# Four layer norms turned before they are scaled, and a stretch without keep-warm products, in an eight-core fused perceiver block

## The chip, the cores and the metric

The kernel runs on the 8 cores of one Trainium2 chip. Each core takes one of the two batch elements and computes all of the first five sub-layers for it. In the last two sub-layers it works out only its own 32 of the 128 rows. No core talks to another. The time is device microseconds of the slowest core.

## What is computed

The reference adds six blocks to x (2 x 128 x 512), each on a layer norm of x:

```python
def _layernorm(x, axis=-1, eps=1e-05):
    m = jnp.mean(x, axis=axis, keepdims=True)
    v = jnp.var(x, axis=axis, keepdims=True)
    return (x - m) / jnp.sqrt(v + eps)

x = x + _L0_xattn_ref(_layernorm(x), ctx_768, ...)   # 8 heads over 2048 keys
x = x + _L0_attn_ref(_layernorm(x), ...)             # gated linear attention, a scan
x = x + _L0_ffn_ref(_layernorm(x), ...)              # top-half rows by a gate, attention among them
x = x + _L1_xattn_ref(_layernorm(x), ctx_768, ...)   # one head over 2048 keys
x = x + _L1_attn_ref(_layernorm(x), ...)             # scores dot^2 / (q^2 + k^2 - 2 dot + 1e-6)
x = x + _L1_ffn_ref(_layernorm(x), ...)              # 16 gated experts
```

The norms are counted from 0 here. Norm 0 precedes the first cross attention, norm 1 the linear attention, norm 2 the row selection, norm 3 the second cross attention, norm 4 the distance attention and norm 5 the experts.

## The kernel before, in words

All five engines run programs written out by hand. Each engine executes its instructions in the written order and waits on semaphores, so that order is the whole schedule. On TensorE (PE) nothing can overtake a product that waits. Helpers record most operations: `mm` (L1297) is any product, `turn` (L1322) a transpose by the identity, `copy` (L587) any ScalarE (ACT) copy.

The rows x live in PSUM, added up there in two halves of 256 columns. A norm i of 1 to 5 then goes:

1. `moments(i)` on VectorE (DVE): statistics of each half (L888), then mean and variance (L890).
2. `inverse_root(i)` on ACT: logarithm (L601) and exponential (L602) give `rstd`, one number a row.
3. `normed(i)` on DVE (L896): each half minus its mean, times `rstd`, into `XN`.
4. `turn_norm(i)` on PE: four turns of 128x128, two for each half, into the banks `XT_BANKS[i]`.
5. `take_xt(i)` on ACT: two copies from PSUM to `XT`. The products that follow read `XT` as their stationary or moving side.

`keep_rows` on DVE (L900) copies the rows from PSUM to `X`, for the next sum. For norm 5 the same is done for the core's 32 rows, with `xn_own`, `e_xt` and `x_own`. In norm 4 PE also takes the core's 32 rows out of `XN` by products with `pick`, which DVE copies to `a_xt` (L1212).

While PE waits for a norm it runs `stay_warm(count, bank)`: products of the identity with itself, whose result nobody reads.

```python
            stay_warm(3, 4)
            turn_norm(1)
            pe.wait_ge(wk_done, 1)
            stay_warm(1, 7)
```

Ahead of this PE turns a weight in four parts (`turn_wk`). ACT takes them out by `take_wk(h)`; the first, `take_wk(0)`, must be done before `stay_warm(1, 7)` may run, and the projections of the norm stand behind that.

In the distance attention (norm 4) PE forms `dot_products(0)`, then the squares of the queries (4 products with `quarter`), then `key_squares(0)`, then `dot_products(1)` and `key_squares(1)`. DVE copies the dots (L1231), adds `a_q2` from the query squares (L1242) and adds the distances (L1237). ACT then takes a logarithm with `a_q2` as its bias (L835), and an exponential (L837).

GpSimd (POOL) clears `gprob_t` (L556) behind `xn_ready` 3, which the second half of norm 1 gives, and later splits the context (`cx_lo`, L565).

Of the kernel before, what the change touches and what calls it, by code (L numbers as in the profile page):

```python
# [24 lines left out]
P = 128  # L25
# [48 lines left out]
def perceiver_program(nc, a, out):  # L74
    ctx = ExitStack()
    with ctx:
# [251 lines left out]
        def sem(name):  # L328
# [64 lines left out]
        a_ps = sem("a_ps")  # L393
        (AXT_PS, AQP_PS, AK0_PS, AQ_PS, AK1_PS, ADOT0_PS, AQ2_PS, ADEN0_PS, ADOT1_PS, ADEN1_PS, AV_PS, APT0_PS, APT1_PS,
         AO_PS, AOP0_PS, AOP1_PS) = range(1, 17)
# [181 lines left out]
        def _(act):  # L577
# [10 lines left out]

            def take_xt(i):

                for c in range(2):
                    act.wait_ge(xt_ps, XT_COUNT[i] + c)
                    copy(XT[:, 2 * c:2 * c + 2, :], by_tile(XT_BANKS[i][c], 2)).then_inc(xt_ready, 1)

# [189 lines left out]
            inverse_root(3)  # L784
            take_xt(3)
            act.wait_ge(cbias_in, 32)
# [35 lines left out]
            inverse_root(4)  # L822
            take_xt(4)
# [5 lines left out]
            act.wait_ge(a_dve, AQ2_DONE)  # L829
            for i, pair in enumerate(PAIRS_OF_TILES):  # L830
                act.wait_ge(a_dve, (ADOT0_DONE, ADOT1_DONE)[i])
                act.activation(a_d2[:, pair, :], a_dot[:, pair, :], ACT.Square, scale=-0.5)
                act.wait_ge(aden_done, i + 1)
                for m in (2 * i, 2 * i + 1):
# [22 lines left out]
            inverse_root(5, OWN)  # L857
            for c, bank in enumerate((3, 1)):
                act.wait_ge(xt_ps, 8 + c)
                copy(e_xt[:, 2 * c:2 * c + 2, :], by_tile(bank, 2, OWN)).then_inc(xt_ready, 1)  # L860
            act.wait_ge(e_ps, EGATE_PS)
# [7 lines left out]
        def _(dve):  # L869
# [22 lines left out]

            def normed(i, rows=P, xn=XN):
                dve.wait_ge(norm_rstd, i + 1)
                for c, half in enumerate(HALVES):
                    dve.tensor_scalar(xn[:, half], PS[0:rows, ROW_BANKS[i][c], 0:W], mv[0:rows, 0:1], rstd[0:rows, :],  # L896
                                      ALU.subtract, ALU.mult).then_inc(xn_ready, 1)

            def keep_rows(i, c, rows=P, kept=X):
                dve.tensor_copy(kept[:, HALVES[c]], PS[0:rows, ROW_BANKS[i][c], 0:W]).then_inc(x_done, 1)  # L900

# [119 lines left out]

            moments(1)
            normed(1)
            keep_rows(1, 0)
            keep_rows(1, 1)
            dve.wait_ge(xt_ready, 3)
# [181 lines left out]
            moments(4)  # L1208
            normed(4)
            keep_rows(4, 0)  # L1210
            dve.wait_ge(a_ps, AXT_PS)
            dve.tensor_copy(a_xt[:, :, :], by_tile(6, KD, OWN)).then_inc(a_dve, 1)  # L1212
            keep_rows(4, 1)
            dve.wait_ge(a_ps, AQP_PS)
# [24 lines left out]

            take_dot(0)  # L1240
            dve.wait_ge(a_ps, AQ2_PS)
            dve.tensor_scalar(a_q2[:, :], PS[:, 1, 0:KD], SQ_EPS, None, ALU.add).then_inc(a_dve, 1)  # L1242
            distances(0)
            take_dot(1)
# [25 lines left out]
            moments(5, OWN)  # L1270
            normed(5, OWN, xn_own)
            keep_rows(5, 0, OWN, x_own)
            keep_rows(5, 1, OWN, x_own)
            dve.wait_ge(e_act, EGATE_DONE)
# [20 lines left out]
        def _(pe):  # L1295
# [28 lines left out]
            def turn_first_norm(bank):  # L1324
# [204 lines left out]

            stay_warm(3, 4)  # L1530
            turn_norm(1)
            pe.wait_ge(wk_done, 1)
# [178 lines left out]

            stay_warm(8, 7)
            turn_norm(3)
# [27 lines left out]
            add_keys(3)  # L1741
            stay_warm(1, 4)
            def chunk_scores(j):
# [71 lines left out]
            ins.then_inc(e_ps, 1)  # L1815
            stay_warm(6, 7)
            pe.wait_ge(own_ready, 5)
            for k in range(KD):
                pe.wait_ge(xn_ready, 8 + k // 2)
                ins = mm(PS[:, 6, tile(k, OWN)], XN[:, tile(k)], pick[:, :], True, True)  # L1820
# [35 lines left out]

            dot_products(0, 7)
            pe.wait_ge(a_act, AQM2_DONE)
# [4 lines left out]
            key_squares(0, 2)  # L1863
            dot_products(1, 0)
# [27 lines left out]
            pe.wait_ge(awo_in, 16)  # L1892
            stay_warm(3, 3)
            pe.wait_ge(aot_act, HPT // 2)
# [10 lines left out]

            stay_warm(8, 2)
            for c, bank in ((0, 3), (1, 1)):
                pe.wait_ge(xn_ready, 10 + c)
                for k in range(2):
                    ins = turn(PS[:, bank, tile(k, OWN)], xn_own[:, tile(2 * c + k)])  # L1910
                ins.then_inc(xt_ps, 1)
# [68 lines left out]
```

## Time and profile before

| | |
|---|---|
| median of 3 runs | 253.17 us (253.09 to 253.32) |
| the profiled execution's own time | 253.17 us |
| its span, slowest core (core 6) | 251.3 us |
| spans of the 8 cores | 250.0 to 251.3 us |
| PE busy (share of the span) | 239.9 us (95%) |
| DVE, ACT, POOL busy | 131.8, 119.0, 33.0 us |
| granted TensorE clock, all cores | 1.0 |

The time of an execution is the span of its slowest core and some 1.9 us around it. Busy time says which engine works much; the chain that ended last says which engine is waited for at each moment. All durations below are of core 6.

### The profile page before, as it was taken

The page shows a single profiled execution, that of the slowest core. Times are in us where ns is not written, and L with a number is a line of the kernel's source. Part 1 is how long each engine was busy: PE and PEld are TensorE (multiplying, and loading weights), DVE is VectorE, ACT ScalarE, POOL GpSimd, SP SyncE. Part 2 cuts the span into 40 slices and gives each one's busy share as a digit, 9 for nine tenths or more (in the row PEclk, how much of TensorE's full clock was granted, in tenths as well). Part 3 has the DMA queues.
Part 4 walks back from the last instruction along what each step waited for, and adds up shares of the span by engine and source line. Part 5 has one row for each costly group of instructions (what it writes and reads, how often), then busy time and mean ns, then how long its engine had stood idle before and what let it go on. Part 6 is the DMA issues. An engine that isn't in the chain of part 4 may idle for free.

```text
span 251.3 us, 4490 instructions; the slowest of 8 cores (250.0 to 251.3 us)
## 1 busy us (share of the span) xinstructions
PE 239.9 (95%) x1807; PEld 194.6 (77%) x1807; DVE 131.8 (52%) x274; ACT 119.0 (47%) x276; POOL 33.0 (13%) x41
## 2 busy tenths in 40 slices
PE   7999999999999999999999997899999998998996
PEld 7878889888888788888787886765698897793652
DVE  0579264647055777667824586616302562547532
ACT  2177456355253667777534547843432332236210
POOL 1000700000000000000650500087312000200000
PEclk9999999999999999999999999999999999999999
DMA  6996500000000400298597975360069689999500
GB/s 157 282 289 91 198 0 3 3 0 0 3 0 0 167 3 0 97 282 269 202 287 227 311 188 158 93 200 3 0 106 317 217 235 274 252 256 284 202 4 10
DMA packets 24036, 35.58 MB, mean 142 GB/s; under 512 B 4208, under 2 KB 10432, under 8 KB 24016
## 3 DMA queue, kind: packets, MB, share of 16 engines
q1 hardware_dynamic: 23872, 35.04, 48.0%
q8 instruction: 14, 0.23, 0.4%
q10 hardware_dynamic: 144, 0.26, 0.3%
q14 instruction: 6, 0.05, 0.1%
HBM read 35.24 MB, written 0.07 MB: 140 GB/s over the span
## 4 chain that ended last, share of the span: by engine, by line
PE 83%; DVE 9%; ACT 4%; issue 2%; POOL 0%; DVEq 0%; ACTq 0%; POOLq 0%
PE PS L1297 69%; PE PS L1322 11%; PE PS L1918 3%; DVE bn L888 2%; DVE negmax L940 1%; DVE XN L896 1%; DVE negmax L943 1%; ACT rstd L601 0%; DVE mv L890 0%; ACT probs L638 0%; DVE xn_own L896 0%; DVE a_p L1248 0%; DVE a_p L1249 0%; ACT rstd L602 0%; DVE a_nmax L1251 0%
## 5 line engine op out<-in xcount | busy, mean ns | idle before, releaser
L904 DVE TENSOR_TENSOR kst<-PS,kst 64x512 fp32r<-64x512 f32 x32 | 22.0, 689 | 23.4 <-ACT kst L587 22.8
L587 ACT ACTIVATE kst<-PS 64x512 fp32r<-64x512 f32 x32 | 19.0, 594 | 13.1 <-PE PS L1297 12.6
L638 ACT ACTIVATE probs<-PS,negmax 128x512 f32<-128x512 f32 x32 | 21.6, 687 | 5.8 <-DVE negmax L943 5.8
L940 DVE TENSOR_REDUCE negmax<-PS 128x1 f32<-128x1024 f32 x16 | 19.2, 1219 | 2.0 <-PE PS L1297 2.0
L1297 PE MATMUL PS<-wkv_hi,ct_hi 128*128 128x512 f32 x48 | 19.1, 397 | 0.0
L1297 PE MATMUL PS<-wkv_lo,ct_hi 128*128 128x512 f32 x48 | 18.7, 390 | 0.0
L1297 PE MATMUL PS<-wkv_hi,ct_lo 128*128 128x512 f32 x48 | 18.7, 390 | 0.0
L1297 PE MATMUL PS<-ident 128*128 128x128 f32 x116 | 17.2, 303 | 1.6 <-POOL ident L520 1.6
L1322 PE MATMUL PS<-ident,probs 128*128 128x128 f32 x128 | 18.2, 274 | 0.4 <-ACT probs L638 0.3
L1322 PEld LDWEIGHTS PS<-ident,probs 128*128 128x128 f32 x128 | 15.2, 140 | 4.1 <-ACT probs L638 1.3
L1297 PE MATMUL PS<-ct_hi,wkv_hi 128*128 128x512 f32 x48 | 18.0, 396 | 0.3 <-DVE wkv_lo L904 0.2
L1297 PE MATMUL PS<-ct_lo,wkv_hi 128*128 128x512 f32 x48 | 17.9, 394 | 0.0
L1297 PEld LDWEIGHTS PS<-ident 128*128 128x128 f32 x116 | 15.9, 216 | 2.4 <-POOL ident L520 1.6
L1297 PE MATMUL PS<-ct_hi,wkv_lo 128*128 128x512 f32 x48 | 17.7, 390 | 0.0
L565 POOL TENSOR_TENSOR cx_lo<-cx,cx_hi 128x1536 fp32r<-128x1536 f32 x4 | 13.7, 3433 | 27.6 <-DVE f_gate L1111 22.0
L587 ACT ACTIVATE vx<-PS 128x512 f32<-128x512 f32 x14 | 8.4, 602 | 15.7 <-PE PS L1297 15.7
L950 DVE COPY probs_t<-PS 128x512 f32<-128x512 f32 x16 | 10.9, 688 | 9.2 <-PE PS L1322 9.2
L1297 PE MATMUL PS<-probs_t,vx 128*64 128x128 f32 x256 | 15.7, 276 | 0.0
L1297 PEld LDWEIGHTS PS<-probs_t,vx 128*64 128x64 f32 x256 | 13.8, 137 | 1.4 <-issue 1.3
L1297 PE MATMUL PS<-kst,q_hi 128*128 128x512 f32 x32 | 14.3, 447 | 0.4 <-ACT probs L638 0.4
L551 POOL CAST gwv_hi<-gwv 128x512 fp32r<-128x512 f32 x4 | 2.5, 617 | 89.7 <-DMA gwo<-in_L_attn_Wo 89.7
L587 ACT ACTIVATE probs_t<-PS 128x512 f32<-128x512 f32 x16 | 9.5, 602 | 8.1 <-PE PS L1322 8.1
(323 smaller groups left out, 482.6 us busy)
## 6 DMA issues: line engine op xcount, KB each, us to landing
e_val<-in_L_ffn_values SPq DMA_DIRECT2D x4, 1024.0 KB, 13.1
cx<-in_ctx SPq DMA_DIRECT2D x2, 1536.0 KB, 11.2
ctx_in<-in_ctx SPq DMA_DIRECT2D x3, 768.0 KB, 7.0
wq_x<-in_L_xattn_Wq SPq DMA_DIRECT2D x1, 1024.0 KB, 13.3
wo_x<-in_L_xattn_Wo SPq DMA_DIRECT2D x1, 1024.0 KB, 5.0
gwv<-in_L_attn_Wv SPq DMA_DIRECT2D x1, 1024.0 KB, 5.1
gwg<-in_L_attn_Wg SPq DMA_DIRECT2D x1, 1024.0 KB, 12.1
gwo<-in_L_attn_Wo SPq DMA_DIRECT2D x1, 1024.0 KB, 14.3
```

The source lines that it names most:

```text
L565: pool.tensor_tensor(cx_lo[:, here, :], cx[:, here, :], cx_hi[:, here, :].bitcast(F32), ALU.subtract).then_inc(cxlo_done, 1)
L587: return act.activation(out_ap, in_ap, ACT.Copy, scale=scale)
L638: act.activation(probs[:, j, :], PS[:, j, :], ACT.Exp, bias=negmax[:, n:n + 1], accum_out=sums[:, n, j:j + 1]).then_inc(exp_done, 1)
L888: ins = dve.bn_stats(bn[0:rows, c, :], PS[0:rows, ROW_BANKS[i][c], 0:W])
L896: dve.tensor_scalar(xn[:, half], PS[0:rows, ROW_BANKS[i][c], 0:W], mv[0:rows, 0:1], rstd[0:rows, :], ALU.subtract, ALU.mult).then_inc(xn_r ...
L904: return dve.tensor_tensor(out_ap, full, high.bitcast(F32), ALU.subtract)
L940: ins = dve.tensor_reduce(negmax2[:, n, i:i + 1], PS[:, 2 * i:2 * i + 2, :], AX.XY, ALU.max, negate=True)
L943: dve.tensor_tensor(negmax[:, n:n + 1], negmax2[:, n, 0:1], negmax2[:, n, 1:2], ALU.min).then_inc(max_done, 1)
L950: dve.tensor_copy(probs_t[n % 3][:, j, :], PS[:, TURN_BANKS[(NCH * n + j) % len(TURN_BANKS)], :]).then_inc(pt_dve, 1)
L1297: return pe.matmul(bank_ap, lhsT, rhs, start=first, stop=last)
L1322: return pe.transpose(out_ap, in_ap, ident[0:n, 0:n])
L1918: ins = pe.matmul(PS[tile(g, OWN), bank, 0:width], lhsT(g, k), rhs(g, k), start=k == 0, stop=k == slices - 1)
```

## The change

Two things are changed, and one order.

**The norms 1, 3, 4 and 5.** DVE now only subtracts the mean (`centred`), which needs no `rstd`. PE turns these centred rows. Beside that `turn_root(i)` on PE, ahead of the turns, turns `rstd` (broadcast along a row) into a row of inverse deviations in PSUM. ACT copies it to `rstd_row` (`take_root_row`), and DVE multiplies the turned halves by it from PSUM into `XT` (`scaled_xt`). The second pair of turns waits until ACT has read the row, since both share a bank. `keep_rows` moves from DVE to ACT. In norm 4 the product with `pick` also gives the 32 columns of the row that `a_xt` needs. Norms 0 and 2 stay as they are.

**Keep-warm products.** From norm 2 on all are gone: `stay_warm(7, 0)` and `(4, 7)` in norm 2, `(8, 7)` in norm 3, `(1, 4)` ahead of the scores, `(6, 7)` in norm 4, `(3, 3)` ahead of the output projection, `(8, 2)` in norm 5. Those of the start and of norm 1 stay.

**Distance attention.** `key_squares(0)` goes ahead of the query squares on PE, `distances(0)` ahead of `a_q2` on DVE, and ACT waits for `a_q2` later.

```diff
+            def take_root_row(i):
+                act.wait_ge(rb_ps, ROOT_COUNT[i])
+                copy(rstd_row[:, 0:root_width(i)], root_in_psum(i)).then_inc(rb_done, 1)
+
+            def keep_rows(i, rows=P, kept=X):
+                for c, half in enumerate(HALVES):
+                    act.wait_ge(xn_ready, 2 * i + c)
+                    copy(kept[:, half], PS[0:rows, ROW_BANKS[i][c], 0:W]).then_inc(x_done, 1)
...
             inverse_root(1)
+            take_root_row(1)
             take_wk(0, WK_BANKS[0])
-            take_xt(1)
+            keep_rows(1)
             take_wk(1, WK_BANKS[1])
...
+            def centred(i, rows=P, xn=XN):
+                for c, half in enumerate(HALVES):
+                    dve.tensor_scalar(xn[:, half], PS[0:rows, ROW_BANKS[i][c], 0:W], mv[0:rows, 0:1], None, ALU.subtract
+                                      ).then_inc(xn_ready, 1)
+
+            def scaled_xt(i):
+
+                dve.wait_ge(rb_done, ROOT_COUNT[i])
+                for c in range(2):
+                    dve.wait_ge(xt_ps, XT_COUNT[i] + c)
+                    dve.tensor_tensor(XT[:, 2 * c:2 * c + 2, :], by_tile(XT_BANKS[i][c], 2),
+                                      rstd_row[:, 0:P].unsqueeze(1).to_broadcast([P, 2, P]), ALU.mult).then_inc(xt_ready, 1)
...
             moments(3)
-            normed(3)
-            keep_rows(3, 0)
-            keep_rows(3, 1)
+            centred(3)
+            scaled_xt(3)
...
+            def turn_root(i):
+
+                rows = OWN if i == 5 else P
+                pe.wait_ge(norm_rstd, i + 1)
+                roots = rstd[0:rows, 0:1].to_broadcast([rows, P])
+                ins = turn(root_in_psum(i)[:, 0:rows], roots)
+                if i == 4:
+                    ins = mm(root_in_psum(i)[:, P:P + OWN], roots, pick[:, :], True, True)
+                ins.then_inc(rb_ps, 1)
+
             def turn_norm(i):
                 for c in range(2):
                     pe.wait_ge(xn_ready, 2 * i + c)
+                    if c == 1:
+                        pe.wait_ge(rb_done, ROOT_COUNT[i])
...
             stay_warm(3, 4)
+            turn_root(1)
             turn_norm(1)
...
-            stay_warm(7, 0)
             pe.wait_ge(gsel_done, 1)
             turn(PS[:, 0, 0:P], gsel[:, 0:1].to_broadcast([P, P])).then_inc(grow_ps, 1)
-            stay_warm(4, 7)
...
-            stay_warm(8, 7)
+            turn_root(3)
             turn_norm(3)
```

PE around norm 3, before. The rows of `f_y` give the last sum of the rows, `ident` alone is `stay_warm`, `XN` the turned halves, `cw_q` the first weight behind the norm:

```order
L1297 MATMUL PS<-fw_o,f_ot 64x256 x8
L1297 MATMUL PS<-X,ident 128x256
L1297 MATMUL PS<-f_y,f_selt 128x256 x2
L1297 MATMUL PS<-ident 128x128 x8
L1322 MATMUL PS<-ident,XN 128x128 x4
L1297 MATMUL PS<-XT,cw_q 128x128 x8
```

The same place in the changed kernel:

```order
L1325 MATMUL PS<-fw_o,f_ot 64x256 x8
L1325 MATMUL PS<-X,ident 128x256
L1325 MATMUL PS<-f_y,f_selt 128x256 x2
L1350 MATMUL PS<-ident,rstd 128x128
L1350 MATMUL PS<-ident,XN 128x128 x4
L1325 MATMUL PS<-XT,cw_q 128x128 x8
```

The eight keep-warm products are gone, and the turn of the root stands in their place, ahead of the turned halves.

ACT around norm 1, before. The first two rows give `rstd`; `cw_kt` are the parts of the turned weight (`take_wk`):

```order
L601 ACTIVATE rstd<-mv,ln_eps 128x1
L602 ACTIVATE rstd<-rstd 128x1
L587 ACTIVATE cw_kt<-PS 128x384
L587 ACTIVATE XT<-PS 128x256 x2
L587 ACTIVATE cw_kt<-PS 128x384
L587 ACTIVATE g1t<-PS 16x128
L587 ACTIVATE cw_kt<-PS 128x384 x2
```

In the changed kernel:

```order
L615 ACTIVATE rstd<-mv,ln_eps 128x1
L616 ACTIVATE rstd<-rstd 128x1
L598 ACTIVATE rstd_row<-PS 128x128
L598 ACTIVATE cw_kt<-PS 128x384
L598 ACTIVATE X<-PS 128x256 x2
L598 ACTIVATE cw_kt<-PS 128x384
L598 ACTIVATE g1t<-PS 16x128
L598 ACTIVATE cw_kt<-PS 128x384 x2
```

The copy of the root row, which waits for PE, has come ahead of the first part of the weight.

PE in the distance attention, before (`quarter` are the squares of the queries, `a_k_205,head_sum` those of the keys):

```order
L1297 MATMUL PS<-a_kt,a_qm 128x128 x2
L1297 MATMUL PS<-quarter,a_qm_207 128x1 x4
L1297 MATMUL PS<-a_k_205,head_sum 128x256
L1297 MATMUL PS<-a_kt,a_qm 128x128 x2
L1297 MATMUL PS<-a_k_205,head_sum 128x256
L1297 MATMUL PS<-aw_v,XT 128x512 x4
```

In the changed kernel:

```order
L1325 MATMUL PS<-a_kt,a_qm 128x128 x2
L1325 MATMUL PS<-a_k_206,head_sum 128x256
L1325 MATMUL PS<-quarter,a_qm_208 128x1 x4
L1325 MATMUL PS<-a_kt,a_qm 128x128 x2
L1325 MATMUL PS<-a_k_206,head_sum 128x256
L1325 MATMUL PS<-aw_v,XT 128x512 x4
```

The first product of the key squares has passed the four of the query squares.

## Rows read from the trace of the kernel before

**Rows 1.** The page, chain that ended last: shares of the span by engine.
```profile
PE 83%; DVE 9%; ACT 4%; issue 2%; POOL 0%; DVEq 0%; ACTq 0%; POOLq 0%
```

**Rows 2.** Timeline of norm 3: start us, us, what, idle before and releaser.
```profile
179.99 0.21 DVE L890 BATCH_NORM_AGGREGATE mv<-bn 128x2 f32<-128x12 f32 x1
...
180.56 0.20 ACT L602 ACTIVATE rstd<-rstd 128x1 f32<-128x1 f32 x1
180.87 0.99 DVE L896 TENSOR_SCALAR XN<-PS,mv,rstd 128x256 f32<-128x256 f32 x2 [0.67 <-ACT rstd L602]
...
182.44 1.86 PEld L1297 LDWEIGHTS PS<-XT,cw_q 128*128 128x128 f32 x16 [0.32 <-issue]
```

**Rows 3.** Chain that ended last through norm 2: start us, us, what.
```profile
155.46 4.24 PE PS L1297 x18
...
161.84 0.21 ACT gsel L756
...
162.10 0.34 PE PS L1322
...
162.56 0.36 DVE f_junk L1104 x2
...
163.62 1.16 PE PS L1297 x8
```

**Rows 4.** Timeline: an ACT copy of 128x128 out of PSUM.
```profile
210.83 0.54 ACT L587 ACTIVATE c_ot<-PS 128x128 f32<-128x128 f32 x2 [2.29 <-PE PS L1322]
```

**Rows 5.** Timeline of DVE, 170 to 179 us.
```profile
170.01 0.42 DVE L1122 TENSOR_TENSOR f_p<-PS,f_max 128x256 f32<-128x256 f32 x1
```

**Rows 6.** Timeline of POOL, 163 to 176 us.
```profile
163.98 10.23 POOL L565 TENSOR_TENSOR cx_lo<-cx,cx_hi 128x1536 fp32r<-128x1536 f32 x3 [22.02 <-DVE f_gate L1111]
```

**Rows 7.** Timeline of norm 1.
```profile
136.27 0.75 PEld L1297 LDWEIGHTS PS<-ident 128*128 128x128 f32 x6
...
136.47 0.47 ACT L587 ACTIVATE cw_kt<-PS 128x384 f32<-128x384 f32 x1
...
137.79 1.80 POOL L556 MEMSET gprob_t<- 128x2048 f32 x1 [8.81 <-DVE XN L896]
137.89 0.30 PEld L1297 LDWEIGHTS PS<-ident 128*128 128x128 f32 x2
...
138.31 0.77 PEld L1297 LDWEIGHTS PS<-XT,wg 128*16 128x16 f32 x8
...
138.61 1.26 DVE L1027 CAST xt_hi<-XT 128x512 fp32r<-128x512 f32 x1 [0.28 <-ACT XT L587]
```

**Rows 8.** Timeline of norm 4.
```profile
215.26 0.20 ACT L602 ACTIVATE rstd<-rstd 128x1 f32<-128x1 f32 x1
...
216.23 0.97 PEld L1297 LDWEIGHTS PS<-pick,XN 128*128 128x128 f32 x8 [0.35 <-issue]
```

**Rows 9.** Timeline of the distance attention.
```profile
223.69 0.97 PEld L1297 LDWEIGHTS PS<-quarter,a_qm 128*128 128x128 f32 x8
...
224.58 0.30 PEld L1297 LDWEIGHTS PS<-a_k,head_sum 128*128 128x128 f32 x2
...
224.79 0.16 DVE L1242 TENSOR_SCALAR a_q<-PS 128x4 f32<-128x4 f32 x1 [0.36 <-PE PS L1297]
...
225.86 0.70 ACT L835 ACTIVATE a_inv<-a_inv,a_q 128x128 f32<-128x128 f32 x2 [0.45 <-DVE a_inv L1237]
```

**Rows 10.** Timeline of norm 5.
```profile
237.50 0.20 ACT L602 ACTIVATE rstd<-rstd 32x1 f32<-32x1 f32 x1
...
238.74 0.22 ACT L587 ACTIVATE e_xt<-PS 128x64 f32<-128x64 f32 x1 [1.03 <-PE PS L1322]
...
239.08 0.62 PEld L1918 LDWEIGHTS PS<-e_key,e_xt 128*32 128x32 f32 x16
```

**Rows 11.** Timeline of PE on core 3, from the start.
```profile
1.57 4.81 PE L1297 MATMUL PS<-ident 128*128 128x128 f32 x28 [1.57 <-POOL ident L520]
```

**Rows 12.** Timeline of PE on core 7, from the start.
```profile
1.57 6.23 PE L1297 MATMUL PS<-ident 128*128 128x128 f32 x28 [1.57 <-POOL ident L520]
```

**Rows 13.** A stretch of PE on core 6: us, PE busy (x), granted clock, DMA share, GB/s.
```profile
3.00:4.00 1.00, 1.00 (x7) 1.00 1.09 367
```

More of the change, by code:

```diff
@@ L57 @@
 XT_COUNT = {1: 2, 3: 4, 4: 6}
+ROOT_COUNT = {1: HEAD_PAIRS + 1, 3: HEAD_PAIRS + 2, 4: HEAD_PAIRS + 3, 5: HEAD_PAIRS + 4}
 WEIGHED_BANKS = (4, 3)
@@ L105, in perceiver_program @@
         ot_x = keep("ot_x", [P, KD, P])
+        rstd_row = at("rstd_row", ot_x_at, [P, P + OWN])
         ident = keep("ident", [P, P])
@@ L310, in tile_cols, with root_width, root_in_psum @@
             return slice(d * P, (d + 1) * P)
+        def root_width(i):
+            return {4: P + OWN, 5: OWN}.get(i, P)
+        def root_in_psum(i):
+            if i == 5:
+                return PS[:, 1, 2 * P:2 * P + OWN]
+            return PS[:, XT_BANKS[i][1], 2 * P:2 * P + root_width(i)]
         def scan_slot(h):
@@ L393, in perceiver_program @@
         a_ps = sem("a_ps")
-        (AXT_PS, AQP_PS, AK0_PS, AQ_PS, AK1_PS, ADOT0_PS, AQ2_PS, ADEN0_PS, ADOT1_PS, ADEN1_PS, AV_PS, APT0_PS, APT1_PS,
+        (AXT_PS, AQP_PS, AK0_PS, AQ_PS, AK1_PS, ADOT0_PS, ADEN0_PS, AQ2_PS, ADOT1_PS, ADEN1_PS, AV_PS, APT0_PS, APT1_PS,
          AO_PS, AOP0_PS, AOP1_PS) = range(1, 17)
@@ L587, in copy @@
                 return act.activation(out_ap, in_ap, ACT.Copy, scale=scale)
[L589 to L593, printed above, removed]
+            def take_root_row(i):
[5 more added lines that the diff above has]
+                    copy(kept[:, half], PS[0:rows, ROW_BANKS[i][c], 0:W]).then_inc(x_done, 1)
             def lay_rows(i, c, count):
@@ L784, in _ @@
             inverse_root(3)
-            take_xt(3)
+            take_root_row(3)
+            keep_rows(3)
             act.wait_ge(cbias_in, 32)
@@ L822, in _ @@
             inverse_root(4)
-            take_xt(4)
+            take_root_row(4)
+            keep_rows(4)
             act.wait_ge(a_dve, AQM_DONE)
@@ L833, in _ @@
                 act.wait_ge(aden_done, i + 1)
+                act.wait_ge(a_dve, AQ2_DONE)
                 for m in (2 * i, 2 * i + 1):
@@ L857, in _ @@
             inverse_root(5, OWN)
-            for c, bank in enumerate((3, 1)):
-                act.wait_ge(xt_ps, 8 + c)
-                copy(e_xt[:, 2 * c:2 * c + 2, :], by_tile(bank, 2, OWN)).then_inc(xt_ready, 1)
+            take_root_row(5)
+            keep_rows(5, OWN, x_own)
             act.wait_ge(e_ps, EGATE_PS)
@@ L891, in moments, with normed @@
                 dve.wait_ge(norm_var, i + 1)
-            def normed(i, rows=P, xn=XN):
+            def normed(i):
                 dve.wait_ge(norm_rstd, i + 1)
                 for c, half in enumerate(HALVES):
[L896 to L900, printed above, removed]
+                    dve.tensor_scalar(XN[:, half], PS[:, ROW_BANKS[i][c], 0:W], mv[:, 0:1], rstd[:, :], ALU.subtract,
+                                      ALU.mult).then_inc(xn_ready, 1)
+            def centred(i, rows=P, xn=XN):
[8 more added lines that the diff above has]
+                                      rstd_row[:, 0:P].unsqueeze(1).to_broadcast([P, 2, P]), ALU.mult).then_inc(xt_ready, 1)
             def low(out_ap, full, high):
@@ L1022, in _ @@
             moments(1)
-            normed(1)
-            keep_rows(1, 0)
-            keep_rows(1, 1)
+            centred(1)
+            scaled_xt(1)
             dve.wait_ge(xt_ready, 3)
@@ L1208, in _ @@
             moments(4)
-            normed(4)
-            keep_rows(4, 0)
+            centred(4)
+            dve.wait_ge(rb_done, ROOT_COUNT[4])
             dve.wait_ge(a_ps, AXT_PS)
-            dve.tensor_copy(a_xt[:, :, :], by_tile(6, KD, OWN)).then_inc(a_dve, 1)
-            keep_rows(4, 1)
+            dve.tensor_tensor(a_xt[:, :, :], by_tile(6, KD, OWN),
+                              rstd_row[:, P:P + OWN].unsqueeze(1).to_broadcast([P, KD, OWN]), ALU.mult).then_inc(a_dve, 1)
+            scaled_xt(4)
             dve.wait_ge(a_ps, AQP_PS)
@@ L1240, in _ @@
             take_dot(0)
+            distances(0)
             dve.wait_ge(a_ps, AQ2_PS)
             dve.tensor_scalar(a_q2[:, :], PS[:, 1, 0:KD], SQ_EPS, None, ALU.add).then_inc(a_dve, 1)
-            distances(0)
             take_dot(1)
@@ L1270, in _ @@
             moments(5, OWN)
-            normed(5, OWN, xn_own)
-            keep_rows(5, 0, OWN, x_own)
-            keep_rows(5, 1, OWN, x_own)
+            centred(5, OWN, xn_own)
+            dve.wait_ge(rb_done, ROOT_COUNT[5])
+            for c, bank in enumerate((3, 1)):
+                dve.wait_ge(xt_ps, 8 + c)
+                dve.tensor_tensor(e_xt[:, 2 * c:2 * c + 2, :], by_tile(bank, 2, OWN),
+                                  rstd_row[:, 0:OWN].unsqueeze(1).to_broadcast([P, 2, OWN]), ALU.mult).then_inc(xt_ready, 1)
             dve.wait_ge(e_act, EGATE_DONE)
@@ L1741, in _ @@
             add_keys(3)
-            stay_warm(1, 4)
             def chunk_scores(j):
@@ L1815, in _ @@
             ins.then_inc(e_ps, 1)
-            stay_warm(6, 7)
             pe.wait_ge(own_ready, 5)
+            turn_root(4)
             for k in range(KD):
@@ L1857, in _ @@
             dot_products(0, 7)
+            key_squares(0, 2)
             pe.wait_ge(a_act, AQM2_DONE)
@@ L1862, in _ @@
             ins.then_inc(a_ps, 1)
-            key_squares(0, 2)
             dot_products(1, 0)
@@ L1892, in _ @@
             pe.wait_ge(awo_in, 16)
-            stay_warm(3, 3)
             pe.wait_ge(aot_act, HPT // 2)
@@ L1903, in _ @@
             mm(PS[0:OWN, ROW_BANKS[5][1], 0:W], fold[:, :], a_op[:, HALVES[1]], False, True).then_inc(rows_ps, 1)
-            stay_warm(8, 2)
+            turn_root(5)
             for c, bank in ((0, 3), (1, 1)):
                 pe.wait_ge(xn_ready, 10 + c)
+                if c == 1:
+                    pe.wait_ge(rb_done, ROOT_COUNT[5])
                 for k in range(2):
```

1 line of the change is left out of this document (removed).

## The prediction

> **What bounds the kernel now.** I read the page first, then the chain that ended last, then timelines of the places that the change touches. The chain gives TensorE 83% of the span [rows 1]. The remainder stands mostly between the sub-layers. There PE waits while a norm goes from VectorE to ScalarE and back. Granted clock is 1.0 throughout, and DMA ends no wait in the chain after the start. So two things can move the time: the length of the hand-overs around a norm, and the speed of PE behind them. Removing PE work counts only where PE has nothing to wait for.
>
> In norm 3 the reader sees such a hand-over. Mean and variance are there at 180.20 and the inverse deviation at 180.76. Only then VectorE normalises (two halves, 0.99 us). PE turns them, ScalarE copies them out, and PE loads the first weight at 182.44 [rows 2]. That is 1.68 us from the end of the exponential.
>
> **Norms 3, 4 and 5: the new path.** Centring needs no root, so its 0.99 us begin beside the logarithm and the exponential. They end about 181.2, and the turns follow. The root itself now goes through four hands. From the end of the exponential:
>
> - to the start of a turn on PE 0.05 us, and from there to its reader 0.46 us. The existing turn of `gsel`, also one broadcast column, shows both: ScalarE ends at 162.05, PE starts at 162.10, VectorE at 162.56 [rows 3];
> - the ScalarE copy of 128x128 takes half of 0.54 us, 0.27 us [rows 4];
> - ScalarE to VectorE 0.11 us, as from 180.76 to 180.87 [rows 2];
> - the multiplication of 128x256, one input from PSUM and one broadcast, 0.42 us as `f_p` [rows 5]. It ran while POOL was at work [rows 6], as it will be in norm 3;
> - VectorE to PE about 0.10 us, an estimate by the other hops.
>
> The sum is 1.41 us, so PE begins at 182.17 where it began at 182.44. That is 0.27 us gained. The 0.46 us contain a VectorE start that waits for two semaphores, and a turn seldom takes so long to reach its reader, so the gain could be 0.4 us. I take 0.32 us. The second half arrives while PE works on the first: eight of the sixteen loads of [rows 2] last 0.93 us, and a turn, a hop and a multiplication take about as long.
>
> In norm 4 the products with `pick` come first on the path. They load from 216.23, waiting for the normalised half [rows 8]. Centred rows are there by then. They have to wait only for PE to finish the root's turn and its product, three loads of 0.12 us (0.97 us for eight) from 215.51. So they start at about 215.87, and the gain is 0.36 us. I take 0.35 us. The multiplied copy `a_xt` replaces a plain copy of as many columns. I cost it at nothing; if it is dearer, `aw_q` waits for the difference.
>
> In norm 5 everything is 32 columns wide. Copy and multiplication fall to about 0.22 us each, the price of a 64-column copy [rows 10]. By the sum above PE would start at 237.70 + 1.16 = 238.86 instead of 239.08, a gain of 0.22 us. With a shorter turn of 32 rows it could be 0.45 us. I take 0.35 us.
>
> **Norm 1: the other sign.** Here PE is not free when the root arrives. The three keep-warm products that stay load until 137.02 [rows 7], and only then can the root turn. Its reader starts at 137.48, and the root row is copied at 137.75. Behind it on ScalarE stands the first part of the turned weight, which in the present kernel runs at 136.47, right behind the exponential. It takes 0.47 us and ends at 138.22. PE waits for it before the last keep-warm product, which runs at 137.89 now. That would become about 138.35, and with its two loads the product with `wg` starts at 138.58 instead of 138.31. I take a loss of 0.25 us. Bounds: a gain of 0.1 us if the turn slips in earlier, a loss of 0.5 us if the copies of the rows, also behind it on ScalarE now, make `g1t` late.
>
> POOL's clearing of `gprob_t` waits for the second half of norm 1 and lasts 1.80 us. It will start about 0.6 us earlier, as centring need not wait for the root, and so right over the multiplications. In this trace it covers a conversion of 512 columns from SBUF, which takes 1.26 us and ends 0.28 us behind the clearing [rows 7]. `f_p`, which reads PSUM and one SBUF tensor, shows no such delay with POOL busy [rows 5, 6], and so I add nothing. If the conversion's row held for the multiplications too, the sum would be 0.9 us worse; that is the third rival. The Trainium skill (SBUF — State Buffer, Who interferes with whom) says that VectorE and GpSimd exclude each other at one pair of ports when VectorE runs a two-port form or has both inputs in SBUF; by it the conversion is blocked, the multiplication, with one input in PSUM, is not, and the sum stays as it is.
>
> **Distance attention.** Today the logarithm at 225.86 waits for the distances, which come behind the query squares on PE [rows 9]. The reordered kernel has the key product ready earlier, and the query squares become the later input. Their loads move from 223.69 by the 0.30 us of the key product, to 223.99. `a_q2` follows 1.10 us after (223.69 to 224.79) and lasts 0.16 us, so the logarithm could start at 225.30. The key squares themselves are not ready at once, which costs part of it. Between 0.2 and 0.5 us I take 0.32 us. The second half follows on ScalarE, in order, by the same amount.
>
> **The products removed.** They stand in waits. In norm 2 PE waits for `gsel` until 162.10 and for the selection until 163.62, with or without them [rows 3]. In norms 3 to 5 their place in the queue would have held up the root's turn, so taking them out is part of the gains above. I cost them at nothing while the clock holds. The rows moved from VectorE to ScalarE (two copies each) fill time in which ScalarE waits; without that cover they would delay the first result that ScalarE takes out in each stage.
>
> **The sum.** -0.32 - 0.35 - 0.35 - 0.32 + 0.25 = -1.09 us. The profiled execution took 253.17 us, which is the median too. The forecast is **252.1 us**. The errors of the five terms make it 251.4 to 252.8.
>
> **Rivals.**
>
> *The clock falls behind norm 2.* PE's last product of the output projection ends at 159.70, and the selection starts at 163.62 [rows 3]. In between it would run a single turn. This is the longest near-idle stretch that the change makes; those of norms 3 to 5 are about half as long. The start of the trace prices it: 28 passes of 128 columns took 4.81 us on core 3 and 6.23 us on core 7 [rows 11, 12], while 28 at the rate of 1.86 us for sixteen [rows 2] take 3.26 us. So PE was at about half speed there, 1.2 instead of 2.4 GHz, after having done nothing. The granted clock says 1.00 even then [rows 13], so it would not betray the fall; durations would. One fall costs 1.6 to 3.0 us where PE is the bound, as it is behind the selection, and any one of eight cores can be the slowest. That gives 253.7 to 255.1 us, less what other waits hide: 254.2. From 1.6 us on the path it decides the sign. For it: the length of the gap, and the different luck of the cores at the start. Against it: a turn stands in the middle, and the changed stretches of norms 3 to 5 are short. The Trainium skill (TensorE: Matmul & The Clock Gate, Part 1: The HAM clock gate) says that the throttled state is the default, and that a pause brings it back until work has been sustained again; by that rule this rival is the outcome. Chance 0.25.
>
> *The chain of hands is as long as the old one.* If each hop costs 0.1 us more than read here, norms 3 to 5 gain nothing, the distance attention pays for norm 1, and the time is 253.1 us. Against it: each hop has a row. Chance 0.07.
>
> *POOL blocks the multiplications of norm 1.* They would wait for the clearing, which would last until about 138.9. `wg` would start at 139.4 instead of 138.58, 0.8 to 0.9 us later than forecast: 253.0 us. Only the conversion speaks for it. Chance 0.05.
>
> **Chances and range.** The forecast has 0.63. About 0.2% (0.5 us) is what a measurement of this kernel can tell from no change. The forecast lies beyond it, the second and third rivals within, and of the clock's 0.25 some 0.19 is slower and 0.06 within. So faster 0.63, same 0.18, slower 0.19. The range goes from 251.4 to 254.2, the middle of the clock's case.
>
> **What would show it.** In the changed profile: `cw_q` loading 1.4 us after the exponential of norm 3 ends instead of 1.7; the `pick` products 0.4 instead of 0.8; `e_key` 1.0 instead of 1.4; `wg` 2.3 us behind the start of the keep-warm products of norm 1 instead of 2.0; the logarithm of the distances about 0.3 us earlier against the first dots. Products of 128x256 behind norm 2 spaced as now mean that the clock held. The prediction is wrong if on some core they are spaced twice as far, or if ScalarE's root row waits for anything but PE.

## The result: 256.3 us, slower than before, and the profile after

The changed kernel takes 256.3 us (median of four runs, 256.16 to 256.73). The kernel before took 253.2 us beside it (253.09 to 253.32). The ratio is 1.0128, with a 95% interval of 1.0115 to 1.014. The forecast was 252.1 us and the range 251.4 to 254.2; both missed. Of the rivals the first one names the cause, but at 254.2 us it was too small by 2.1 us.

In some executions, whatever the kernel, the cores of one die or of both show a lower granted clock and the time is some per cent longer; times, medians and counts below leave these executions out, which keeps one or two of five or six for each of the first four experiments.

The profiled execution took 256.35 us, on core 3 with a span of 254.3 us. First three of the eight cores: span, and the mean granted clock of TensorE.

```profile
core 0: 253.8 us, clock 0.980
...
core 3: 254.3 us, clock 0.980
...
core 5: 251.3 us, clock 0.986
```

Every core now shows a mean granted clock below 1: 0.980 on the slowest two, 0 and 3, and 0.986 or 0.987 on the other six. The page's row of granted clock in 40 slices shows where on core 3, and its chain by engine answers to [rows 1].

```profile
PEclk9999999999999999999999999869999999999979
...
PE 85%; DVE 8%; ACT 3%; issue 2%; POOL 0%; ACTq 0%; POOLq 0%; DVEq 0%
```

Two dips stand there, one at about 165 us and one at about 243 us, and PE has more of the chain than before, although it was given less to do. The stretches of core 3 make this exact. Behind them stands one stretch each of cores 4 and 6 (columns: us; busy time and count of PE, PEld (PE's weight loads), DVE, ACT and POOL; granted clock, DMA share, GB/s; the rows of cores 4 and 6 are of PE alone).

```profile
159.80:162.90 3.10, 0.32 (x1) 0.13 (x1) 2.56 (x7) 2.00 (x9) 0.00 (x0) 1.00 0.59 161
162.90:169.73 6.83, 6.01 (x27) 4.08 (x29) 1.44 (x7) 2.09 (x4) 5.66 (x2) 0.50 0.72 196
169.73:180.00 10.27, 9.94 (x106) 5.77 (x104) 4.28 (x13) 3.60 (x10) 4.58 (x2) 1.00 0.01 2
...
241.40:244.80 3.40, 3.40 (x68) 2.26 (x64) 0.77 (x3) 0.17 (x1) 0.00 (x0) 0.50 0.02 5
...
core 4: us, PE busy (x), PEclk, DMA share, GB/s
...
183.60:187.00 3.40, 3.40 (x18) 0.50 0.45 51
...
core 6: us, PE busy (x), PEclk, DMA share, GB/s
...
218.90:222.30 3.40, 3.40 (x18) 0.51 0.97 237
```

In norm 2 PE runs one product of 0.32 us in 3.1 us, and then works at half the clock, 1.2 instead of 2.4 GHz, until 169.73. I call such a stretch at half the clock a fall. Core 3 falls again behind norm 5, at 241.4. Core 4 falls at norm 3 instead and core 6 in norm 4. In this execution each of the eight cores falls once behind norm 2 and once more: cores 4, 5, 7 at norm 3, cores 1, 6 in norm 4, cores 0, 2, 3 behind norm 5. The gaps ahead are of the same length on all of them, so which gap costs a core its clock differs from core to core.

The timeline of core 3 shows the gaps and the new paths: norm 1, a wait of PE ahead of norm 2 that both kernels have, then norms 2, 3, 4, the distances and norm 5.

```profile
136.14 0.75 PEld L1325 LDWEIGHTS PS<-ident 128*128 128x128 f32 x6
...
136.81 0.14 PEld L1350 LDWEIGHTS PS<-ident,rstd 128*128 128x128 f32 x1
136.84 1.80 POOL L567 MEMSET gprob_t<- 128x2048 f32 x1 [8.00 <-DVE XN L917]
...
137.22 0.28 ACT L598 ACTIVATE rstd_row<-PS 128x128 f32<-128x128 f32 x1 [0.79 <-PE PS L1350]
137.40 0.49 ACT L598 ACTIVATE cw_kt<-PS 128x384 f32<-128x384 f32 x1
137.53 0.98 DVE L925 TENSOR_TENSOR XT<-PS,rstd_row 128x256 f32<-128x256 f32 x2 [0.81 <-ACT rstd_row L598]
...
138.09 0.42 DVE L925 TENSOR_TENSOR XT<-PS,rstd_row 128x256 f32<-128x256 f32 x1
...
138.35 0.22 PEld L1325 LDWEIGHTS PS<-XT,wg 128*16 128x16 f32 x3
...
138.55 0.43 DVE L1052 CAST xt_hi<-XT 128x512 fp32r<-128x512 f32 x1
...
155.54 0.67 PE L1325 MATMUL PS<-gsq,head_sum 128*128 128x256 f32 x2 [1.10 <-ACT grs L745]
...
162.19 0.32 PE L1350 MATMUL PS<-ident,gsel 128*128 128x128 f32 x1 [2.42 <-DVE XN L912]
...
163.72 0.80 PE L1325 MATMUL PS<-f_sel,XN 128*128 128x128 f32 x2 [1.20 <-DVE f_sel L1133]
...
183.44 0.20 ACT L616 ACTIVATE rstd<-rstd 128x1 f32<-128x1 f32 x1
...
183.70 0.32 PE L1350 MATMUL PS<-ident,rstd 128*128 128x128 f32 x1 [1.66 <-ACT rstd L616]
...
184.06 0.28 ACT L598 ACTIVATE rstd_row<-PS 128x128 f32<-128x128 f32 x1 [0.41 <-PE PS L1350]
...
184.37 0.98 DVE L925 TENSOR_TENSOR XT<-PS,rstd_row 128x256 f32<-128x256 f32 x2 [0.38 <-ACT rstd_row L598]
...
184.91 0.41 PEld L1325 LDWEIGHTS PS<-XT,cw_q 128*128 128x128 f32 x3 [0.26 <-issue]
...
217.71 0.20 ACT L616 ACTIVATE rstd<-rstd 128x1 f32<-128x1 f32 x1
...
218.06 0.30 PE L1350 MATMUL PS<-ident,rstd 128*128 128x128 f32 x1 [1.07 <-ACT rstd L616]
...
218.31 0.97 PEld L1325 LDWEIGHTS PS<-pick,XN 128*128 128x128 f32 x8
...
226.26 1.08 PEld L1325 LDWEIGHTS PS<-quarter,a_qm 128*128 128x128 f32 x8
...
227.72 0.69 ACT L852 ACTIVATE a_inv<-a_inv,a_q 128x128 f32<-128x128 f32 x2 [0.70 <-DVE a_q L1268]
...
239.36 0.20 ACT L616 ACTIVATE rstd<-rstd 32x1 f32<-32x1 f32 x1
...
239.62 0.24 PE L1350 MATMUL PS<-ident,rstd 32*128 32x32 f32 x1 [1.30 <-ACT rstd L616]
...
240.46 0.19 PEld L1957 LDWEIGHTS PS<-e_key,e_xt 128*32 128x32 f32 x8
```

Read the number in square brackets on the PE rows: 2.42 and 1.20 us of idle in norm 2, 1.66 in norm 3, 1.07 in norm 4, 1.30 in norm 5. In the kernel before, PE sat idle for 0.86 and 0.31 us in norm 2 and for 0.32 us at most in norms 3 to 5; keep-warm products filled the rest:

```profile
162.10 0.32 PE L1322 MATMUL PS<-ident,gsel 128*128 128x128 f32 x1 [0.86 <-ACT gsel L756]
...
163.62 0.60 PE L1297 MATMUL PS<-f_sel,XN 128*128 128x128 f32 x3 [0.31 <-DVE f_sel L1108]
...
181.47 0.89 PE L1322 MATMUL PS<-ident,XN 128*128 128x128 f32 x4 [0.32 <-DVE XN L896]
```

To see what each part is worth I cut every core's trace at the first instruction of twelve places: the first `bn_stats` of each norm, and PE's first load of `wg`, `f_sel`, `cw_q`, `aw_q`, of the first dot product, of the turn of the probabilities, and of `e_key`. In these two traces a stage on cores at full clock repeats within 0.1 us, mostly within 0.03, so a fall stands out. The stage that the table leaves out, from the turn of the probabilities to norm 5, takes 5.77 us in both.

| stage | before, us | after, full clock | after, with a fall |
|---|---|---|---|
| norm 1 to `wg` | 3.48 | 3.65 | |
| `wg` to norm 2 | 20.54 | 20.60 | |
| norm 2 to `f_sel` | 4.77 | 4.77 | |
| `f_sel` to norm 3 | 15.57 | none | 16.9 to 17.1 on six cores, 18.4 on two |
| norm 3 to `cw_q` | 3.25 | 2.83 | |
| `cw_q` to norm 4 | 31.36 | 31.34 | 32.6 on three cores |
| norm 4 to `aw_q` | 3.96 | 3.66 | |
| `aw_q` to first dot | 5.49 | 5.49 | 7.10 on two cores |
| first dot to turn of the probabilities | 7.05 | 6.77 | |
| norm 5 to `e_key` | 3.02 | 2.54 | |
| `e_key` to end | 12.18 | 12.18 | 13.8 on three cores |

The restructured parts gain 0.42 + 0.30 + 0.28 + 0.48 = 1.48 us and lose 0.17 + 0.06 = 0.23, 1.25 us in all. On core 3 the two falls cost 2.79 + 1.64 = 4.43 us (18.36 and 13.82 us against 15.57 and 12.18). Between the slowest cores of the two traces the stages add up to +3.15 us, the earlier arrival at norm 1 takes 0.13 off, and the time outside the span adds 0.16: 3.18 us, the difference of 256.35 and 253.17.

### The profile page after: what moved, and what is told of

Its sections match the earlier page's. It is cut to its first block, busy times and chain, and to the rows that moved or that the text cites. A ratio compares the mean times of both kernels' runs of the same rounds, so it can differ in the third digit from the quotient of the medians.

```text
span 254.3 us, 4364 instructions; the slowest of 8 cores (251.3 to 254.3 us)
## 1 busy us (share of the span) xinstructions
PE 236.3 (93%) x1739; PEld 188.9 (74%) x1739; DVE 130.6 (51%) x274; ACT 119.5 (47%) x280; POOL 32.5 (13%) x41
## 4 chain that ended last, share of the span: by engine, by line
PE 85%; DVE 8%; ACT 3%; issue 2%; POOL 0%; ACTq 0%; POOLq 0%; DVEq 0%
PE PS L1325 70%; PE PS L1350 11%; PE PS L1957 4%; DVE negmax L966 1%; DVE bn L904 1%; DVE negmax L969 0%; ACT probs L652 0%; DVE XN L912 0%; ACT rstd L615 0%; DVE a_p L1274 0%; DVE mv L906 0%; DVE a_nmax L1276 0%; DVE a_p L1273 0%; ACT rstd_row L598 0%; ACT c_p L812 0%
## 5 line engine op out<-in xcount | busy, mean ns | idle before, releaser
L1325 PEld LDWEIGHTS PS<-probs_t,vx 128*64 128x64 f32 x256 | 13.8, 137 | 1.4 <-issue 1.3
L1325 PE MATMUL PS<-kst,q_lo 128*128 128x512 f32 x32 | 12.6, 393 | 0.0
L598 ACT ACTIVATE ct_hi<-PS 128x512 fp32r<-128x512 f32 x12 | 6.5, 599 | 9.3 <-PE PS L1350 9.3
```

Of the source, the lines that this page charges most:

```text
L598: return act.activation(out_ap, in_ap, ACT.Copy, scale=scale)
L1325: return pe.matmul(bank_ap, lhsT, rhs, start=first, stop=last)
```

## Experiments

Theory A, when the experiments began: the restructuring gains 1.25 us, and the missing keep-warm products cost more, each gap being a cause of its own. Theory B: the falls come from the new order of the norm. Theory C: the gap in norm 2 is the one cause, and the later falls follow on it.

**e1_before_bare: the kernel before without the products.**

```diff
-            stay_warm(7, 0)
...
-            stay_warm(4, 7)
...
-            stay_warm(8, 7)
...
-            stay_warm(1, 4)
...
-            stay_warm(6, 7)
...
-            stay_warm(3, 3)
...
-            stay_warm(8, 2)
```

> The kernel before with one edit: its keep-warm products from norm 2 to the output are gone (norm 2: 7 and 4, norm 3: 8 and 1, norm 4: 6, output of the distances: 3, norm 5: 8); norms and distances as before. Theory A (the removed products held the clock, nothing else of the change costs): every core falls to half speed behind norm 2 and once more in norm 3, 4 or 5, as in the changed kernel, whose cores lost 1.55 or 2.80 us to the first fall and 1.3 to 1.6 us to the second: 253.2 + 2.8 + 1.6 = 257.6 us, and not under 256.0. Theory B (the falls come from the new norm's order, with its shorter bursts on TensorE, not from the missing products): 253.2 us, granted clock 1.00 throughout.

Measured: 260.6 us in both executions. Theory B is out: with the old order of the norms the clock falls too. A has the direction and misses the size by 3 us: all eight cores fall behind norm 2, in norm 3 and behind norm 5, and cores 4 and 7 in norm 4 as well. Stretches of core 7, PE alone:

```profile
163.30:180.00 16.70, 16.37 (x141) 0.90 0.28 104
...
183.60:216.00 32.40, 31.29 (x179) 0.95 0.76 233
...
219.00:226.00 7.00, 7.00 (x34) 0.53 0.95 268
...
241.00:250.00 9.00, 6.91 (x98) 0.81 0.01 3
```

Each of these stretches, behind norms 2, 3, 4 and 5, has a clock below 1. The old norm leaves longer gaps, since nothing can be turned before the root is there: 2.31 us in norm 3, 1.72 in norm 4, 1.94 in norm 5. So taking away the products costs the old kernel 7.4 us (253.2 to 260.6), more than the new one, as the next run shows.

**e2_after_warm: the changed kernel with the products.** Norm 2 gets its 7 and 4 back, the single one and the three theirs, and ahead of each root's turn stand as many as end before the root arrives.

```diff
+            stay_warm(7, 7)
             turn_root(3)
...
+            stay_warm(4, 7)
             pe.wait_ge(own_ready, 5)
             turn_root(4)
...
+            stay_warm(6, 2)
             turn_root(5)
```

> The changed kernel with keep-warm products put back, as many as before where nothing waits behind them (norm 2: 7 and 4, then 1 and 3), and sized to end before the root arrives ahead of the root's turn (norm 3: 7, norm 4: 4, norm 5: 6). Theory A (the four norms and the reordered distances gain what their stages show in the changed kernel, -0.42 -0.30 -0.48 -0.28 +0.17 +0.07 = -1.24 us, and the clock holds again): 251.9 us, granted clock 1.00. Rival (the stages look short only because they start at another phase, or the products in front delay the root's turn): 252.6 to 253.2 us.

Measured: 252.05 and 252.71 us. Six cores of the profiled execution, all with a granted clock of 1.00, have spans of 248.8 to 250.1 us (250.0 to 251.3 in the kernel before). On these cores the stages are those of the table but for norm 5, 2.70 for 2.54 us: with six products ahead of the root's turn the stage is 0.16 us longer. By the stages the restructuring is worth 1.25 - 0.16 = 1.09 us here, by the two times 0.5 to 1.1 us. Putting the products back takes 3.6 to 4.3 us off the changed kernel (256.3).

**e3_after_n2_warm and e4_after_n345_warm: which gap.** Only norm 2 has its products back in the first (shown here), everything but norm 2 in the second.

```diff
+            stay_warm(7, 0)
             pe.wait_ge(gsel_done, 1)
             turn(PS[:, 0, 0:P], gsel[:, 0:1].to_broadcast([P, P])).then_inc(grow_ps, 1)
+            stay_warm(4, 7)
```

> The changed kernel with the keep-warm products of norm 2 alone put back (7 ahead of the turn of gsel, 4 behind it). Theory A (each near-idle gap is a cause of its own): the first fall is gone, the second one of norms 3 to 5 stays at 1.3 to 1.6 us: 251.9 + 1.6 = 253.5 us. Theory C (one cause, norm 2; the later falls only follow on the first): no fall at all, 251.9 us.

> The changed kernel with keep-warm products in norms 3, 4, 5 and the output of the distances put back (7, 1, 4, 3, 6), none in norm 2. Theory A: the fall behind norm 2 stays, 2.8 us on the slowest core (1.55 us on those that are lucky), and no other comes: 251.9 + 2.8 = 254.7 us. Theory C (later falls follow on the first, whatever stands in norms 3 to 5): a second fall somewhere behind, about 256.3 us.

Measured: 254.47 us for e3, in one execution. Two cores of its list:

```profile
core 3: 250.7 us, clock 0.993
...
core 5: 252.7 us, clock 0.986
```

No core falls behind norm 2 (15.57 us to norm 3 on all eight), and yet each falls later, five once and three twice, which gives 0.993 and 0.986. Theory C is out. The slowest core has two falls, so the time is 1 us over what one would give. For e4, 255.07 us in the profiled execution and 256.11 in another: in the profiled one all eight fall behind norm 2, by 1.5 us on four cores and by 2.8 to 3.0 on the other four (a long fall), and none falls later. In the other, cores 2 and 3 have a mean granted clock of 0.975, lower than one long fall gives (0.987), and no trace of it was kept. By the two profiles the gaps of norms 3 to 5 and that of norm 2 are separate causes.

**e6_n2_first_gap and e7_n2_second_gap: the two halves of norm 2.** The products of norms 3 to 5 are there. In e6 only the 7 ahead of the turn of `gsel` are back, in e7 only the 4 behind it.

> All keep-warm products put back (7, 1, 4, 3, 5 in norms 3 to 5) but the 4 between the turn of gsel and the selection in norm 2; the 7 ahead of the turn are there. TensorE then has 1.2 us with nothing to do ahead of the turn (as always) and 1.4 us behind it. Theory (the fall needs the long stretch before the turn): no fall, 251.9 us. Rival (any of the two gaps is enough): 1.5 to 2.9 us behind norm 2 on some cores, 253.4 to 254.8 us.

> All keep-warm products put back but the 7 ahead of the turn of gsel in norm 2; the 4 behind it are there. TensorE has 2.4 us with nothing to do ahead of the turn. Theory: this stretch is the one that drops the clock, though perhaps not on every core: 253.4 to 254.8 us, a fall behind norm 2 on at least four cores. Rival (only both gaps together drop it): 251.9 us.

Measured: e6 253.48 us (ratio to the kernel before 1.0009, interval 1.0000 to 1.0019), e7 253.21 us (0.9995, interval 0.9981 to 1.0008). My theory for e6 fell and that for e7 held, though e7's time lies 0.2 us under its range: either half alone is enough to drop the clock, on 50 of 80 cores in ten executions of e6 and on 61 of 80 in ten of e7. The waits left in e6 measure 0.86 and 1.20 us, not the 1.2 and 1.4 us of the expectation. The profile of e6 has cores of both kinds, core 3 first and then core 0 (columns as in the other rows of PE alone):

```profile
159.40:162.70 3.30, 1.25 (x10) 1.00 0.71 258
162.70:163.40 0.70, 0.69 (x6) 1.00 1.04 401
163.40:166.80 3.40, 3.39 (x31) 1.00 0.54 207
...
160.10:163.40 3.30, 1.26 (x10) 1.00 0.64 135
163.40:164.10 0.70, 0.68 (x6) 0.97 1.19 313
164.10:167.50 3.40, 3.40 (x18) 0.50 0.90 263
```

Both cores ran ten products in the 3.3 us ahead, 1.25 and 1.26 us of work. Core 3 keeps its clock and gets through 31 products in 3.4 us; core 0 loses it and gets through 18. The work ahead does not tell them apart; the last section says what does.

**e9_no_n3, e10_no_n4, e11_no_n5, e12_no_small: one place at a time.** All start from the kernel of e5_best_norm1, below, which has no fall, and take away the products of norm 3, of norm 4, of norm 5, and the 1 and the 3 elsewhere.

> The kernel of e5_best_norm1 without its 7 keep-warm products in norm 3; all others stay. TensorE then runs one turn between the rows into norm 3 and the turns of the centred rows. Theory (a gap of about 1.7 us ahead of one turn drops the clock on some cores, as on three of eight in e3_after_n2_warm, and costs 1.25 us there, the slowest core with them): 252.8 us, the stage from norm 3 to norm 4 longer on some cores and at 2.83 + 31.36 us on the others. Rival (the fall in e3_after_n2_warm needed the state that an emptier kernel leaves): 251.5 us, no fall.

> The kernel of e5_best_norm1 without its 4 keep-warm products in norm 4; all others stay. Theory: a fall in norm 4 on some cores (three of eight in e3_after_n2_warm), 1.6 us each, between aw_q and the first dot product: 253.1 us, or 251.5 us in executions in which no core has it. Rival (the gap, about 1 us ahead of the root's turn, is short enough): no fall on any core, 251.5 us.

> The kernel of e5_best_norm1 without its 5 keep-warm products in norm 5; all others stay. Theory: a fall behind norm 5 on some cores (five of eight in e3_after_n2_warm), 1.6 us each, in the last stage: 253.1 us. Rival: no fall, 251.5 us.

> The kernel of e5_best_norm1 without the 1 keep-warm product ahead of the chunk scores and the 3 ahead of the distances' output; norms 2 to 5 keep theirs. Theory (the waits there are short and stand between long products): 251.5 us, no fall, no change. Rival: one fall on some cores, 1.3 to 1.6 us, 252.8 to 253.1 us.

Measured, against 253.2 us of the kernel before on the same chip: 252.61 us (ratio 0.9981, interval 0.9969 to 0.9992), 252.70 us (0.9971, 0.9957 to 0.9986), 252.64 us (0.9973, 0.9957 to 0.9989) and 251.36 us (0.9919, 0.9904 to 0.9934). The first three theories hold within 0.5 us and the fourth within 0.2: the 1 and the 3 products protect nothing. One execution of e10 had no fall on any core and took 251.78 us; the other five took 252.46 to 252.93. Counting the cores whose mean granted clock shows a fall (0.993 or less), over all counted executions; the one trace of e10 has no fall, so that its 13 are of norm 4 follows from what was taken out:

| PE's idle time (place) | cores with a fall |
|---|---|
| 2.42 and 1.20 us (norm 2, changed kernel, e1 and e4, profiles) | 24 of 24 |
| 2.42 and 0.31 us (norm 2, e7) | 61 of 80 |
| 0.86 and 1.20 us (norm 2, e6) | 50 of 80 |
| 1.66 us (norm 3, e9) | 33 of 56 |
| 1.30 us (norm 5, e11) | 37 of 72 |
| 1.07 us (norm 4, e10) | 13 of 48 |
| 0.86 and 0.31 us in norm 2, the others filled (e5, e12) | 0 of 64 |

Eight cores draw from such odds at once and the slowest one sets the time, so even 13 of 48 costs five executions of six 0.7 to 1.15 us against the sixth.

**e8_before_distances: the reordered distances alone.** The three moved lines of the diff, on the kernel before.

> The kernel before with the reordered distances alone (key squares ahead of the query squares on TensorE, first distances ahead of a_q2 on VectorE, the wait for a_q2 moved to the logarithm); norms and keep-warm products as before. Theory: the stage from the first dot product to the turn of the probabilities falls from 7.05 to 6.77 us, as in the changed kernel, and the time by 0.28 us to 252.9. Rival (the gain in the changed kernel came from the norm, whose key squares were ready earlier): 253.2 us, the stage at 7.05.

Measured: 252.98 us (ratio 0.9987, interval 0.9974 to 0.9999), and the stage takes 6.76 to 6.78 us on all eight cores. The gain is the reordering's own.

**e5_best_norm1: all products back, five in norm 5, and a new norm 1.** The first lines of the diff are ScalarE's, the others TensorE's.

```diff
             inverse_root(1)
-            take_root_row(1)
             take_wk(0, WK_BANKS[0])
+            take_root_row(1)
             keep_rows(1)
...
-            stay_warm(3, 4)
+            stay_warm(1, 4)
             turn_root(1)
```

> The changed kernel with keep-warm products put back everywhere (norm 2: 7 and 4, norm 3: 7, then 1, norm 4: 4, output: 3, norm 5: 5 in place of the 6 of e2_after_warm), and norm 1 laid out anew: one keep-warm product in place of three ahead of the root's turn, and ScalarE takes the first part of the turned weight ahead of the root row. My theory: one product less in norm 5 gives back the 0.16 us by which its stage was longer (2.70 for 2.54 us); in norm 1 the root row comes about 0.2 us earlier and wg waits for the multiplication alone, so the stage falls from 3.65 to about 3.25 us (3.48 in the kernel before). Sum from 252.05 us: 251.5 us. Rival for norm 1 (the products' absence lets the clock fall there, or the first part of the weight delays the root row by as much as the turn gains): 3.5 to 3.65 us in that stage, 251.9 us, or 253 and more with a fall.

Measured: 251.56 us, ratio 0.9935 (0.9916 to 0.9954). Norm 1 to `wg` falls to 3.13 us, 0.12 better than expected, and no core falls. The two edits in norm 1 were made together, so the run does not part their shares. Timeline of norm 1 on core 5:

```profile
136.62 0.47 ACT L598 ACTIVATE cw_kt<-PS 128x384 f32<-128x384 f32 x1
136.76 0.13 PEld L1350 LDWEIGHTS PS<-ident,rstd 128*128 128x128 f32 x1
...
137.12 1.80 POOL L567 MEMSET gprob_t<- 128x2048 f32 x1 [8.00 <-DVE XN L917]
137.12 0.28 ACT L598 ACTIVATE rstd_row<-PS 128x128 f32<-128x128 f32 x1
...
138.11 0.55 PEld L1325 LDWEIGHTS PS<-XT,wg 128*16 128x16 f32 x6
...
138.45 0.75 DVE L1052 CAST xt_hi<-XT 128x512 fp32r<-128x512 f32 x1
```

ScalarE copies the first part of the weight in the time in which PE turns the root, and the root row starts right behind it. With the 1 and the 3 products left out as well (e12_no_small) the time is 251.36 us, 0.8% below the kernel before and 1.9% below the changed one. It has the lowest time of all kernels run here, but its interval and that of e5 overlap.

## Why the prediction was wrong, point by point

- **The step that failed** is "I cost them at nothing while the clock holds" with, in the first rival, "those of norms 3 to 5 are about half as long" and "the changed stretches of norms 3 to 5 are short". The term for the removed products was 0 and measures 4.4 us on the slowest core of the changed kernel, 2.8 behind norm 2 and 1.6 behind norm 5, since the clock does not hold: it falls behind norm 2 on 24 of 24 cores, and the waits of 1.07 to 1.66 us in norms 3 to 5 drop it on 27% to 59% of the cores.
- **The first rival** had the mechanism and the place of the larger fall, and its price of one fall, 1.6 to 3.0 us, is nearly right (1.4 to 2.8 us behind norm 2 in the changed kernel). It was too small because it counted one fall. Every core has a second one of 1.3 to 1.6 us: 252.1 + 2.8 + 1.6 = 256.5 us. A chance of 0.25 was too low: after the start, PE's longest wait in the trace of before is 1.1 us, so nothing there had shown the clock to survive 2.42 and 1.20 us. The two points weighed against it, a turn in the middle and short gaps elsewhere, did not save the clock. The Trainium skill (TensorE: Matmul & The Clock Gate, Part 1: The HAM clock gate) has the throttled state as the default to which a pause brings TensorE back; the granted clock of 0.50 behind norm 2 on every core agrees.
- **"It would not betray the fall"** was wrong too. The granted clock of 1.00 in the slow start [rows 13] misled me. On core 6 the trace's clock record begins 5.8 us after the first instruction (4.4 to 7.8 us on the cores of all traces), and a stretch without a record shows as 1.00; later falls are recorded, as 0.50 in the stretches above.
- **Norm 3**: forecast -0.32 us, measured -0.42; `cw_q` loads 1.27 us after the exponential instead of 1.68 [rows 2]. The turn reached its reader in 0.36 us (183.70 to 184.06), not 0.46, and the copy's reader followed it after 0.03 us, not 0.11.
- **Norm 4**: forecast -0.35, measured -0.30. The `pick` products start 0.40 us after the exponential, as forecast; 0.07 is lost behind them, before `a_xt`, which follows their first load after 1.19 us instead of 1.12; `a_xt` itself takes 0.29 us in both kernels, so costing it at nothing was right. What takes the 0.07 us was not found out.
- **Norm 5**: forecast -0.35, measured -0.48; `e_key` loads 0.90 us after the exponential, not 1.0.
- **Distances**: forecast -0.32, measured -0.28, in e8 as well.
- **Norm 1**: forecast +0.25, measured +0.17 to `wg` (2.21 us behind the first keep-warm load, 2.04 before [rows 7]) and +0.06 up to norm 2. The cause named, the three keep-warm products and the copy behind the root row, fits: e5 changes both at once and turns the loss into a gain of 0.35 us.
- **The second and third rivals** are out. The chain of hands is shorter than the old one, and the multiplications of norm 1, forecast at 0.42 us each, take 0.42 us each right under POOL's clearing (136.84 to 138.64): the row of 0.98 us at 137.53 holds two, and the second, by itself at 138.09, shows the 0.42.
- The sum of the five terms was -1.09 us and came out at -1.25. With the products in place the time is 252.05 and 252.71 us (e2), the first of them what was forecast for the whole change.

## What to carry to other kernels

A keep-warm product in a wait is priced by the stretch behind the wait, not by the wait: look at how long PE would sit idle without it, what little it does around that, and what would then run at 1.2 GHz. A change that shortens a wait and one that empties it should be timed apart, since here they pull with -1.25 and +4.4 us. With eight cores, a fall that hits one core in four still sets the time of most executions, so a profile of one execution without a fall (as the one of e10) proves nothing; count over all cores and executions. Size the filler so that it ends before the data comes, by the trace's starts: six products in norm 5 cost 0.16 us that five do not.

## What the runs showed of the hardware that was not expected

- A wait as short as 1.07 us (norm 4, ahead of one turn, ten products of 32 columns and four more turns) dropped the clock on 13 of 48 cores. Its length alone does not do it: PE also waits 1.10 us ahead of norm 2 in every kernel here (the row at 155.54), between products of 256 columns, and no trace has a fall there.
- The same code with the same waits fell on one core and not on another in one execution (e6, cores 0 and 3). The traces' clock records, counted from the start of each core's own record, tell them apart. The fall behind norm 2 begins at 157.01 us on all 38 cores that have it (changed kernel, e1, e4, e6, e7), whatever the kernel. In e6 the seven cores that fall begin norm 2 at 151.3 to 152.2 us and core 3, which does not, at 153.0; in e7 seven begin it at 152.1 to 153.6 and core 4, which does not fall, at 151.6. The fall is the long one on the six cores of the changed kernel and e4 that begin norm 2 at 152.7 us or later, and the short one on the ten that begin it earlier. So the moment of the fall is not set by the program, and where the wait lies against it decides. This is a reading of the traces; no run moved the one against the other.
- A fall costs different amounts by place: 1.2 to 1.3 us behind norm 3, 1.6 us in norm 4 (3.1 us for the long one on two cores of e1) and behind norm 5, and 0.9 to 1.6 us or, where it is the long one, 2.8 to 3.0 us behind norm 2.
- The conversion `xt_hi` took 1.26 us in the kernel before, 0.43 in the changed one and 0.75 in e5. Its start differs, its end does not: it stands 0.28, 0.34 and 0.28 us behind the end of POOL's clearing (139.59 and 139.87 [rows 7], 138.64 and 138.98, 138.92 and 139.20). In the changed kernel it starts only 0.09 us ahead of the clearing's end; the other two carry the reading. So a conversion that starts under the clearing waits for its end, and the multiplications out of PSUM, which ran under the same clearing in 0.42 us each, do not. The Trainium skill (SBUF — State Buffer, Who interferes with whom) says that a conversion can run in a form that takes the ports shared with GpSimd, and that a VectorE instruction outside such forms with at most one input in SBUF does not contend; the rows agree with both.
